# Attention in one bank scheme: K and V projections through the value products' bank, turned blocks evicted by VectorE alone

## What was changed

- The K and V projections of a head's steps go through bank 0, which the value products also use; the turned groups have the ring of banks 1 to 3 to themselves (the first four projections, before the heads, stay in the ring, save the last of them).
- TensorE: of a step's projection units only the first stands ahead of the value products and the turning, the others behind.
- VectorE evicts all turned groups, high and low, and no longer shares them with ScalarE. Its order in a step becomes: row maxima, first projection's low part, turned groups, denominator, the probabilities' low part (`p_low`) of the step before, the value products' low part (`o_low`), the other projections' low parts.
- ScalarE takes a step's first projection between the second and the third chunk of the exponentials.

```diff
+        items = [("kv", item[3]) for item in kv_items(u // 8, u % 8)]
+        USES += items[:1]
         if u >= 2:
             USES += [("tr", (u - 2, x)) for x in range(len(turns(u - 2)))]
+        USES += items[1:]
+        KV_BANK0 += [n for _, n in items]
...
+        if use[0] == "kv" and use[1] in KV_BANK0:
+            bank = 0
+        elif use[0] == "kv" or use[1][0] < 127:
+            bank, n_ring = 1 + n_ring % 3, n_ring + 1
...
             use_free(e, ("kv", n))
+            if n in KV_BANK0 and n >= 12:
+
+                e.wait_ge(o_lo, 2 * h - 1 if not is_k else 2 * (h - 1))
...
-                for item in kv_items(h, i):
+                for item in kv_items(h, i)[:1]:
                     KV(item)
                 for step in pv_steps(h, i):
                     PV(*step)
                 if 8 * h + i >= 2:
                     TR(8 * h + i - 2)
+                for item in kv_items(h, i)[1:]:
+                    KV(item)
...
             for x, (lo, b0, nb) in enumerate(turns(u)):
-                if lo:
-                    e.wait_ge(tr_mm, TURN0[u] + x + 1)
-                    e.tensor_copy(turned(u, x), loaded(u, x)).then_inc(te_lo, 1)
+                e.wait_ge(tr_mm, TURN0[u] + x + 1)
+                e.tensor_copy(turned(u, x), loaded(u, x)).then_inc(te_lo if lo else te_hi, 1)
...
                 row_max(u)
+                for item in kv_items(h, i)[:1]:
+                    kv_low(item)
+                if u >= 2:
+                    t_evict(u - 2)
+                denom(u)
                 if u:
                     p_low(u - 1)
-                denom(u)
-                for item in kv_items(h, i):
-                    kv_low(item)
                 for ph, g, half in pv_steps(h, i):
                     if half:
                         o_low(ph, g)
-                if u >= 2:
-                    t_evict(u - 2)
+                for item in kv_items(h, i)[1:]:
+                    kv_low(item)
...
-                exps(8 * h + i)
-                for item in kv_items(h, i):
+                exps(8 * h + i, 0, 2)
+                for item in kv_items(h, i)[:1]:
                     kv_high(item)
+                if i >= 4:
+                    exps(8 * h + i, 2, 4)
...
-                if 8 * h + i >= 2:
-                    t_evict(8 * h + i - 2)
```

More of the change, by code:

```diff
@@ L316, in pv_steps @@
         return []
-    USES = [("kv", item[3]) for item in K0]
+    USES, KV_BANK0 = [("kv", item[3]) for item in K0], [K0[3][3]]
     for u in range(128):
-        USES += [("kv", item[3]) for item in kv_items(u // 8, u % 8)]
+        items = [("kv", item[3]) for item in kv_items(u // 8, u % 8)]
+        USES += items[:1]
         if u >= 2:
             USES += [("tr", (u - 2, x)) for x in range(len(turns(u - 2)))]
+        USES += items[1:]
+        KV_BANK0 += [n for _, n in items]
     USES += [("tr", (126, x)) for x in range(4)] + [("tr", (127, x)) for x in range(4)]
@@ L329, in build_program @@
         n_turns += len(turns(u))
-    U_BANK, U_PREV, last_use = {}, {}, {}
-    for n, use in enumerate(USES):
-        bank = 1 + n % 3 if use[0] == "kv" or use[1][0] < 127 else 1 + use[1][1] % 2
+    U_BANK, U_PREV, last_use, n_ring = {}, {}, {}, 0
+    for use in USES:
+        if use[0] == "kv" and use[1] in KV_BANK0:
+            bank = 0
+        elif use[0] == "kv" or use[1][0] < 127:
+            bank, n_ring = 1 + n_ring % 3, n_ring + 1
+        else:
+            bank = 1 + use[1][1] % 2
         U_BANK[use], U_PREV[use] = bank, last_use.get(bank)
@@ L941, in PV @@
                 e.wait_ge(te_lo, n_turned // 2)
-                e.wait_ge(kv_lo, 4 + 8 * h + 4)
+                if h + 1 < H:
+                    e.wait_ge(kv_lo, 8 * h + (16 if g else 12))
+                else:
+                    e.wait_ge(kv_lo, 4 + 8 * h + 4)
                 if 2 * h + g:
@@ L1301, in t_evict @@
             pt_free(e, u)
+            if u == 0:
+                e.wait_ge(g_out, 16 * 32)
             for x, (lo, b0, nb) in enumerate(turns(u)):
-                if lo:
-                    e.wait_ge(tr_mm, TURN0[u] + x + 1)
-                    e.tensor_copy(turned(u, x), loaded(u, x)).then_inc(te_lo, 1)
+                e.wait_ge(tr_mm, TURN0[u] + x + 1)
+                e.tensor_copy(turned(u, x), loaded(u, x)).then_inc(te_lo if lo else te_hi, 1)
         def o_low(h, g):
@@ L1532, in kv_high, with exps @@
                 e.activation(v_t(h, 0, 4 * j, 512), o, AF.Copy, scale=V_SCALE).then_inc(kv_hi, 1)
-        def exps(u):
+        def exps(u, c0, c1):
             e.wait_ge(nm_d, u + 1)
@@ L1537, in exps @@
                 e.wait_ge(p_lo, u - 1)
-            for ch in range(CH[u], CH[u + 1]):
+            for ch in range(CH[u] + c0, CH[u] + c1):
                 bank, w, k0, c0 = CHUNKS[ch]
@@ L1541, in exps @@
                              accum_out=den_t(u, ch - CH[u])).then_inc(e_d, 1)
[L1543 to L1549, removed]
         def o_high(h, g):
@@ L1567, in scalar_prog @@
                         o_high(ph, g)
-                if 8 * h + i >= 2:
-                    t_evict(8 * h + i - 2)
-        t_evict(126)
-        t_evict(127)
+                for item in kv_items(h, i)[1:]:
+                    kv_high(item)
         o_high(15, 1)
```

## What the kernel has to compute

```
xn = layernorm(x)                                  # x: 4 x 2048 x 2048, float32
nq, nkv = rmsnorm(xn @ w_cq), rmsnorm(xn @ w_ckv)  # ranks 1536 and 512
q = nope(nq) | rope(nq);  k = nope(nkv) | rope(xn @ w_k_rope);  v = nkv @ w_dv * scale
probs = softmax(causal(q @ k.T * scale))           # 16 heads, 128 + 64 dims
s = (probs @ v) @ w_proj
h = xn @ W1.T; a = gelu(round(clip(h / 0.1)) * 0.1)
out = x + s * silu(a @ W2.T)
```

## Baseline

| what | value |
|---|---|
| time, median of 3 runs | 4150.87 us (4125.26 lowest, 4829.07 highest) |
| the profiled execution's own time | 4130.02 us |
| its span (slowest core) | 4128.4 us |
| TensorE busy over the span | 3914.8 us, 95% |
| VectorE, ScalarE, GpSimd busy | 44%, 23%, 28% |
| TensorE, VectorE, ScalarE busy from 3200 to 3400 us | 183.18, 118.18, 84.17 us of 200 |
| granted clock in that stretch | 0.98 |
| denominator on VectorE (L1289, L1291) | 0.16 us each |

### Profiler output for the unedited kernel

The page is one execution under the profiler, slowest core; times in us unless marked ns, Lnnn a source line. Parts: engine busy times, 40 slices in busy tenths (PEclk is TensorE's granted clock), DMA queues, the critical chain, the costliest instruction groups (busy, mean ns, idle before and its releaser), DMA issues.

```text
span 4128.4 us, 71379 instructions; the slowest of 8 cores (4117.7 to 4128.4 us)
## 1 busy us (share of the span) xinstructions
PE 3914.8 (95%) x27348; PEld 2454.9 (59%) x27348; DVE 1828.7 (44%) x3189; ACT 948.9 (23%) x1780; POOL 1176.3 (28%) x984
## 2 busy tenths in 40 slices
PE   7889999997999999989999999998989898989999
PEld 5775444444666666656666666566566656564444
DVE  4431026633444444434444444365655565663221
ACT  5331112211111111121111111244444444432000
POOL 2103345431111111111111111144544454554221
PEclk8999999998999999999999999999999999999999
DMA  5213336543444444465444444601111111124762
GB/s 168 71 45 75 77 83 173 118 112 66 82 82 82 82 82 82 82 159 100 81 82 82 82 82 82 169 24 35 30 35 29 35 29 35 29 51 117 194 153 82
DMA packets 134955, 346.81 MB, mean 84 GB/s; under 512 B 16480, under 2 KB 37216, under 8 KB 132448
## 3 DMA queue, kind: packets, MB, share of 16 engines
q0 software_dynamic: 72064, 196.12, 25.5%
q1 hardware_dynamic: 62560, 146.13, 11.7%
HBM read 454.38 MB, written 50.33 MB: 122 GB/s over the span
## 4 chain that ended last, share of the span: by engine, by line
PE 87%; issue 3%; DMA 3%; DVE 2%; POOL 2%; ACT 2%; SPq 0%; DVEq 0%; ACTq 0%; POOLq 0%
PE pb L873 10%; PE pb L874 10%; PE pb L838 9%; PE pb L839 9%; PE pb L724 9%; PE pb L726 9%; PE pb L725 9%; PE pb L933 3%; PE pb L977 2%; PE pb L978 2%; PE pb L979 2%; POOL heap L673 2%; PE pb L950 2%; PE pb L951 2%; PE pb L952 2%
## 5 line engine op out<-in xcount | busy, mean ns | idle before, releaser
L724 PE MATMUL pb<-heap 128*128 128x512 bf16 (+2 forms) x2880 | 817.9, 302 | 5.9 <-DVE heap L1129 2.3
L838 PE MATMUL pb<-heap 128*128 128x256 f16 x3584 | 790.5, 273 | 29.6 <-DVE heap L1215 13.3
L725 PE MATMUL pb<-heap 128*128 128x512 bf16 (+2 forms) x2880 | 817.4, 301 | 0.0
L726 PE MATMUL pb<-heap 128*128 128x512 bf16 (+2 forms) x2880 | 816.7, 301 | 0.0
L839 PE MATMUL pb<-heap 128*128 128x256 f16 x3584 | 790.4, 273 | 0.0
L873 PE MATMUL pb<-heap 128*128 128x512 f16 x2048 | 777.9, 380 | 7.3 <-DVE heap L1243 7.3
L874 PE MATMUL pb<-heap 128*128 128x512 f16 x2048 | 777.9, 380 | 0.0
L673 POOL TENSOR_SCALAR heap<-heap 128x256 bf16<-128x256 f32 (+7 forms) x128 | 406.9, 3179 | 560.4 <-PE pb L933 470.1
L1246 DVE TENSOR_TENSOR heap<-heap,pb 128x512 f32<-128x512 f32 x480 | 324.7, 686 | 362.8 <-PE pb L874 362.8
L633 POOL TENSOR_TENSOR heap<-heap 128x1024 f16<-128x1024 f32 x64 | 135.7, 2120 | 1113.2 <-ACT heap L1506 1113.2
L838 PEld LDWEIGHTS pb<-heap 128*128 128x128 f16 x3584 | 351.9, 98 | 79.2 <-issue 31.0
(11 more groups left out here) (136 smaller groups left out, 4771.5 us busy)
## 6 DMA issues: line engine op xcount, KB each, us to landing
heap<-w POOLq DMA_DIRECT2D x256, 512.0 KB, 9.3
heap<-wdq SPq DMA_DIRECT2D x48, 384.0 KB, 3.7
heap<-wpr SPq DMA_DIRECT2D x64, 256.0 KB, 3.4
heap<-xall SPq DMA_DIRECT2D x15, 1024.0 KB, 5.9
heap<-wcq SPq DMA_DIRECT2D x24, 512.0 KB, 4.7
heap<-xall SPq DMA_DIRECT2D x36, 256.0 KB, 9.5
heap<-wdq POOLq DMA_DIRECT2D x48, 192.0 KB, 4.6
qD<-heap POOLq DMA_DIRECT2D x32, 256.0 KB, 4.8
```

The lines of the kernel that those rows point to most:

```text
L724: e.matmul(o, wh, xh, start=first, stop=False)
L725: e.matmul(o, wh, xl, start=False, stop=False)
L726: return e.matmul(o, wl, xh, start=False, stop=last)
L838: e.matmul(pp(i), w1_t(p, sl, j), tv(v, 0, j), start=(j == 0), stop=False)
```

## On the chip

New time over old: 1.0254, so slower.

The changed kernel took 4,236.13 and 4,259.19 us, 1.0254 times the kernel before (95% interval 1.0144 to 1.0364); measured once more on another chip, 4,230.37 and 4,241.14 us, 1.0261 times (1.0229 to 1.0292). It is slower by 2.5 to 2.6%, 105 us by the first measurement and 108 us by the second. Its profiled execution took 4,259.19 us, with a span of 4,257.6 us. Times in this document are those of executions in which no die was held back.

A forecast was written before the change was run, and what follows sets the result against it. With no matmul added or removed, the 87 us of old waits bounded the gain. New waits of 8.3 us against 5.8 a head added 38 us in 15 heads to about 4,132 us; forecast 4,168 us, range 4,112 to 4,208.

The forecast's parts named there:

- the old waits: TensorE's attention-stage waits before turned groups for a shared-ring bank: 87 us, 5.8 us in each of 15 heads, all removed.
- the fourth turned group: Needs the first group's bank, emptied after a projection's low part: TensorE waits 1.2, 0.95, 0.8 us in steps 6, 0, 1.
- new waits: TensorE's waits after the change, laid out for one head: 8.3 us against 5.8, 2.5 us a head, 38 us in 15 heads.
- The wait for bank 0 at the head's end: First V projection waits 4.1 us: bank free 6.2 us after the last value product, other work fills about 2.1 us.
- the four operations named for it: VectorE at the head's end: four copies 2.2 us, denominator 0.4, low part of 1792 probabilities 2.08, value products' low part 0.69.
- The wait in step 1: Bank freed behind step 7's 2048 probabilities at about 10.1 us, TensorE's other work passed by 9.0: 1.2 us.
- a wait costs its own length: In the 38 us sum, each new TensorE wait counted only at its length; no clock term was given.
- the end of the program would be untouched: The sum covered 15 heads only and gave no term for the span behind the last head.
- The way to the other side: At the head's end VectorE runs ahead, only 3 us for fourth groups stay: 42 us less, 4,090 us; no separate chance given.

## Looking back

### Why the prediction was wrong

The forecast was 4,168 us with a range of 4,112 to 4,208; the kernel took 4,230 to 4,259 us, 2.5 to 2.6% more than before. The main cause of the loss is that VectorE takes the probabilities' low part last, ahead of the value products' low part, at the end of each head. TensorE then stands still 3.2 us for bank 0, and its clock is halved for 6.8 us around its restart. With this one operation put early in step 7 and nothing else changed, the kernel took 4,168 to 4,172 us, and the attention stage was 1,108.4 us long instead of 1,179.8 (before the change 1,080.3).

- **That all 87 us of the old waits stood before turned groups in the shared ring: right. That their causes would go: in part.** TensorE no longer waits for a bank that a projection's low part or ScalarE's copy must empty. But the fourth turned group waits for VectorE's copy of the first, and that copy stands behind a projection's low part in VectorE's list, as the forecast itself counted (59.1 us in 41 places of the changed kernel).
- **That new waits would outweigh the old ones by 2.5 us a head, 38 us in all: right in sum, partly by luck.** TensorE's idle time in the stage rose from 95.9 to 137.1 us, by 41.2 us. The single terms missed both ways. The wait for bank 0 at the head's end was put at 4.1 us and is 3.2 us (44.3 us in 14 heads): the bank was to be free 6.2 us after the last value product, but the four operations named for it add up to 5.4 us, and the trace has 4.9 us from the first copy's start to the low part's end. The wait in step 1 was put at 1.2 us and is at most 0.9 us (8.0 us in 14). The fourth turned group was put at 0.95 and 0.8 us in steps 0 and 1 and waits 0.65 and 0.90 us in one head; it was put at 1.2 us in step 6 and waits 2.9 us: ahead of its bank's copy stands not only a projection's high part, but the row maxima, which VectorE begins only after the low part of an earlier step, and then the exponentials. The 1.7 us too little there made up for the rest. (38 us on 4,132 are 4,170, not 4,168; nothing hangs on it.)
- **That a wait costs its own length: wrong, and this is the step that failed.** The sum took matmuls at the same speed behind the new waits. In windows of 1 us, the granted clock falls to 0.50 (1.2 GHz) twice in every head of the changed kernel that has both waits, once around the end of the 2.9 us of step 6 and once around the end of the 3.2 us at the head's end, and once more near the stage's end: 31 stretches. In the kernel before there are 10 in the 16 heads. Summing one minus the clock over these windows gives 78 us lost against 22 us, 56 us more, and the busy time of the same matmuls rose by 58.3 us. With 15 more matmuls of 512 columns put into the wait at each head's end, the clock there stayed at 1.00 and the kernel took 4,195 to 4,199 us: less than the changed kernel, with 50 us more work. The page "TensorE: Matmul & The Clock Gate" of the Trainium skill (Part 1) says that the throttled state is the default and that activity releases it; the filled wait agrees. Its section "HAM oscillation — how this bites in real kernels" reckons the loss as the throttled time times one half, as the 0.50 rows here do.
- **The price could be read before the change.** The kernel before has 16 waits of 2.7 to 4.2 us in the stage. Its 10 stretches all lie at the ends of such waits; its many waits of 1.1 us have none. One of them, in the kernel before (the turning, then two windows):

```profile
3223.49 1.29 PE L933 MATMUL pb<-heap 128*128 128x128 bf16 x12 [2.75 <-DVE heap L1268]
```

```profile
3223.00:3224.00 1.00, 0.51 (x7) 0.42 (x7) 0.94 (x2) 0.00 (x0) 0.00 (x0) 0.89 0.00 0
3224.00:3225.00 1.00, 1.00 (x12) 0.95 (x10) 0.62 (x1) 0.00 (x0) 0.00 (x0) 0.50 0.00 0
```

- **That the end of the program would be untouched: an omission.** Behind the last head the span grew by 10.3 us (7.4 us in a second profile). In the changed kernel VectorE takes the low part of the last step (3.81 us, behind a wait of 4.81 us for GpSimd) ahead of the copies that TensorE needs for its fourth group. TensorE stands still 7.92 us for them, and the clock reads 0.50 until 3,895 us; behind the last head of the kernel before no such wait was longer than 1.9 us. With ScalarE taking the high groups back these 10 us stayed (379.1 against 379.0 us): the wait then stood before the first output matmul, 6.71 us behind a copy on VectorE. What order would win them back was not tried.
- **The way to the other side, that VectorE runs ahead at the head's end and its low parts are not in the way: not so.** VectorE was ahead, by 2.57 us, but stood idle for them, because the copies come before the low part in its list and the turning had not begun.
- **The rivals.** VectorE's doubled copies are not the cause: with ScalarE evicting the high groups again the kernel still took 4,225 to 4,228 us. Nor is it enough to free bank 0 first: with the value products' low part ahead of everything but the row maxima and the first projection's low part the time was 4,219 to 4,226 us, as 3.1 us a head of waiting moved to the turned groups of the same step and the next. The other parts of the change (the second projection behind the turning, ScalarE's projection between the exponentials) were not undone alone; they were in place where the stage came back to 1,077.4 us.
- **What remained after the one move** was the fourth groups' wait and the end of the program. With the first turned group also copied ahead of the projection's low part the stage took 1,077.4 us, no longer than before the change, and the kernel 4,138 to 4,146 us.

### What to carry to other kernels

Price a new wait of the engine that sets the pace by what it does to the clock as well as by its length: here a standstill of 3.2 us in every head cost as much again (6.8 us at half clock, TensorE at work in 5.9 of them, some 3 us lost), while the waits of up to 1.2 us left the clock at 1.00. Look first at how the clock behaves behind the waits that the kernel already has. When an in-order engine's list is rearranged, look for its idle time (2.57 us ahead of the turning) and put the long operation that nobody awaits yet there, not behind the point where another engine begins to wait. Moving only the short operation that frees the buffer shifts the wait to the next one.

### What the runs showed of the hardware

The drop of the clock hangs on more than one wait's length. The changed kernel has a wait of 2.9 us in step 6 in 15 heads, and the clock fell at all 15. With the wait at the head's end filled, the same 2.9 us dropped it in 8 of 15 heads, and with that wait cut to 1.2 us in 9 of 15. So a part of what these two runs won back was won in step 6. In the kernel with the first group copied ahead, whose wait in step 6 is 1.9 us (26.9 us in 14 places), it fell in 7 heads. No stretch at 0.50 in the attention stage of any profile here stood without a wait of at least 1.6 us. In the kernel with matmuls in the wait, around one of the waits behind which it did fall (step 6), in stretches of 2 us:

```profile
3226.00:3228.00 2.00, 0.25 (x3) 0.28 (x4) 1.49 (x4) 1.64 (x5) 2.00 (x2) 0.86 0.00 0
3228.00:3230.00 2.00, 2.00 (x10) 0.88 (x8) 1.75 (x5) 0.00 (x0) 0.64 (x2) 0.50 0.04 8
```

GpSimd's operations grew when VectorE's low part ran beside them. The group of 2048 columns, kernel before, changed kernel, and the kernel with the low part early in step 7:

```profile
L673 POOL TENSOR_SCALAR heap<-heap 128x2048 bf16<-128x2048 f32 x15 | 81.6, 5437 | 81.0 <-PE pb L933 81.0
```

```profile
L682 POOL TENSOR_SCALAR heap<-heap 128x2048 bf16<-128x2048 f32 x15 | 106.2, 7078 | 106.1 <-DVE heap L1309 106.1
```

```profile
L682 POOL TENSOR_SCALAR heap<-heap 128x1792 bf16<-128x1792 f32 x15 | 92.8, 6187 | 17.5 <-DVE heap L1309 17.5
L682 POOL TENSOR_SCALAR heap<-heap 128x2048 bf16<-128x2048 f32 x15 | 81.6, 5437 | 102.6 <-DVE heap L1309 102.6
```

In the changed kernel each of these runs beside VectorE's low part of 2.08 us, and takes 7.08 instead of 5.44 us; moved away from it, it takes 5.44 us again, while the group of 1792 columns, which still has a low part beside it, stays at 6.19 us (4.80 before). One of them:

```profile
3286.16 7.10 POOL L682 TENSOR_SCALAR heap<-heap 128x2048 bf16<-128x2048 f32 x1 [7.15 <-DVE heap L1309]
```

The page "SBUF — State Buffer" of the Trainium skill (section "SBUF: two separate sides") says that an operation of VectorE with two inputs in SBUF, the cores' on-chip memory, and one of GpSimd that reads SBUF share a pair of ports, and that the one that starts first holds it for its whole length. The rows agree: VectorE's operation starts at 3285.87 us, GpSimd's 0.29 us later, so 1.79 of the 2.08 us are left, and GpSimd takes 1.64 us more. Neither VectorE nor TensorE waited for GpSimd's results in the stage (2750 to 3780 us), so it cost no time there.
